# Feed-forward front: biases in a constant feature, bf16 halves, features on partitions, softmax weights on GpSimd, scan matmuls by corner

**Profiler page.** How to read it: one execution, slowest core, us unless ns; L and a number is a source line. 1 busy time by engine, 2 the same in 40 slices (tenths; PEclk the granted TensorE clock), 3 DMA queues, 4 the chain that set the end, 5 groups by cost and what they waited for, 6 DMA issues and landing times. The chain is left out here.

```text
span 2088.9 us, 43299 instructions
## 1 busy us (share of the span) xinstructions
PE 1578.5 (76%) x14133; PEld 1113.4 (53%) x14134; DVE 1187.6 (57%) x2967; ACT 798.9 (38%) x1733; POOL 698.7 (33%) x821
## 2 busy tenths in 40 slices
PE   4588747999999999999999999886760000699990
PEld 4466524565664655646556566555660000599980
DVE  6478654654756647557376564426765111377774
ACT  3467532333433334333243333223561111466760
POOL 0388520130300302104012040221633666477770
PEclk9799856979999999999899989878665555799995
DMA  4590110000000000000000000002000111344438
GB/s 109 63 122 0 54 37 1 1 1 1 2 2 1 2 3 2 1 1 2 3 1 1 1 1 1 1 1 100 1 0 22 42 44 42 100 138 138 140 117 241
DMA packets 106069, 80.30 MB, mean 38 GB/s; under 512 B 11115, under 2 KB 100791, under 8 KB 105285
## 3 DMA queue, kind: packets, MB, share of 16 engines
q1 hardware_dynamic: 88772, 57.31, 11.8%
q0 software_dynamic: 8704, 16.93, 2.3%
q10 hardware_dynamic: 8448, 4.20, 0.7%
HBM read 33.55 MB, written 31.74 MB: 31 GB/s over the span
## 5 line engine op out<-in xcount | busy, mean ns | idle before, releaser
L1255 POOL TENSOR_TENSOR t_b_Rf<-t_b_dtA,t_b_LTM 128x512 f32<-128x512 f32 x32 | 33.3, 1042 | 720.9 <-DVEq L1179 720.9
L1985 POOL DMA_INDIRECT moe_outs<-t_f_yo,t_f_XR x144 | 172.6, 1198 | 78.5 <-issue 57.6
L1894 PE MATMUL PS<-t_IDB,t_f_XR 128*128 128x128 bf16 x288 | 28.3, 222 | 219.0 <-DMA t_f_XR<-moe_rows 218.2
L1832 POOL DMA_INDIRECT moe_rows<-t_d_XR,t_d_pos x128 | 126.0, 984 | 73.5 <-issue 69.5
L1894 PEld LDWEIGHTS PS<-t_IDB,t_f_XR 128*128 128x128 bf16 x288 | 19.3, 99 | 220.1 <-DMA t_f_XR<-moe_rows 220.1
L1909 PE MATMUL PS<-t_f_xT,t_d_wall 128*128 128x256 bf16 x432 | 118.9, 275 | 1.8 <-issue 1.7
L1910 PE MATMUL PS<-t_f_xT,t_d_wall 128*128 128x256 bf16 x432 | 118.4, 274 | 0.0
L1911 PE MATMUL PS<-t_f_xT,t_d_wall 128*128 128x256 bf16 x432 | 118.4, 274 | 0.0
L878 PE MATMUL PS<-t_b_sth,t_b_winh 128*128 128x512 bf16 x288 | 110.0, 382 | 0.0
L879 PE MATMUL PS<-t_b_stl,t_b_winh 128*128 128x512 bf16 x288 | 109.5, 380 | 0.0
L880 PE MATMUL PS<-t_b_sth,t_b_winl 128*128 128x512 bf16 x288 | 109.5, 380 | 0.0
(11 more groups left out here) (383 smaller groups left out, 4848.8 us busy)
## 6 DMA issues: line engine op xcount, KB each, us to landing
t_f_wt<-t_d_wall SPq DMA_DIRECT2D x72, 192.0 KB
moe_rows<-t_a_fill SPq DMA_DIRECT2D x1, 9360.0 KB, 76.0
t_f_XR<-moe_rows SPq DMA_DIRECT2D x72, 130.0 KB, 2.3
t_g_y<-moe_outs SPq DMA_DIRECT2D x32, 256.0 KB, 5.9
t_X<-in_x SPq DMA_DIRECT2D x8, 512.0 KB, 7.3
out_x<-t_X ACTq DMA_DIRECT2D x16, 256.0 KB, 5.9
t_d_w<-in_dw SPq DMA_DIRECT2D x1, 3072.0 KB, 14.6
t_b_WinT<-in_bWin SPq DMA_DIRECT2D x1, 2336.0 KB, 8.1
```

What stands on the lines that cost most here:

```text
L1832: pool.indirect_dma_start(XS, bass.IndirectOffsetOnAxis(pos[:, k, b:b + 1], 0), XR[:, r, k, j, :], None, bounds_check=NT2 * TT2 - 1, oob_i ...
L1985: pool.indirect_dma_start(YS, bass.IndirectOffsetOnAxis(XR[:, r, j, P:P + 1].bitcast(I32), 0), yo[:, r, j, :], None, bounds_check=2 * C["B ...
```

**Starting point.**

| what | value |
|---|---|
| profiled execution | 2090.84 us, span 2088.9 us |
| TensorE (PE) busy | 1578.5 us, 76% |
| VectorE (DVE) busy | 1187.6 us, 57% |
| ScalarE (ACT) busy | 798.9 us, 38% |
| GpSimd (POOL) busy | 698.7 us, 33% |
| 900 to 1000 us, inside `ffn0` | PE 97.42, DVE 64.02, ACT 38.68, POOL 23.09 us busy, granted clock 0.97 |

**Computes.**

```python
fx = (x @ W_fx.T + b_fx).reshape(B, N, H, P).transpose(0, 2, 1, 3)      # H, P, G = 8, 64, 64
xm = (x @ W_x.T + b_x).reshape(B, N, H, P).transpose(0, 2, 1, 3)
sw = softmax((xm @ W_slice.T + b_slice) / temp, axis=-1)
snorm = sw.sum(2)
st = einsum('bhnc,bhng->bhgc', fx, sw) / (snorm + 1e-05)[..., None]
st = st.transpose(0, 2, 1, 3).reshape(B, G, 512)
ot = _hydra(st, ...)          # in-projection, convolution, two-way scan over G, norm, out-projection
out = einsum('bhgc,bhng->bhnc', ot, sw).transpose(0, 2, 1, 3).reshape(B, N, 512)
return out @ out_w.T + out_b
```

**Change tried.** The front now sets the last (128th) feature to a constant 1 (the normalised rows sum to zero, so the weights of feature 127 are folded into the others) and puts the biases in its place. The normalised tile and the softmax weights are split into a high and a low bf16 half. The token sum comes out with features on partitions, beside a sum of the weights broadcast over all partitions by a matmul with ones; ScalarE adds the epsilon, VectorE takes the reciprocal and multiplies. The product of exponentials and inverse sums, and the low half, move to GpSimd. The output product takes bf16 halves too. The scan's 64x64 matmuls are reordered so that consecutive ones go to different corners of the array. Core of the diff:

```diff
@@ TensorE, front @@
-                        pe.transpose(PS[:, 4, 0:P], xn[:, j % 2, 0:P], IDF[:, :]).then_inc(s_tr, 1)
+                        for i in range(2):
+                            last = pe.transpose(psx[:, i * P:(i + 1) * P], xhl[:, j % 4, i, :], IDB[:, :])
-                            pe.matmul(PS[:, 5, :], xnT[:, :], WXS[:, :], start=True, stop=False)
-                            pe.matmul(PS[:, 5, :], ONB[:, :], LBP[:, :], start=False, stop=True).then_inc(s_lg, 1)
+                        pe.matmul(PS[:, 5, :], xnT[:, 0:P], WXh[:, :], start=True, stop=False)
+                        pe.matmul(PS[:, 5, :], xnT[:, 0:P], WXl[:, :], start=False, stop=False)
+                        pe.matmul(PS[:, 5, :], xnT[:, P:], WXh[:, :], start=False, stop=True).then_inc(s_lg, 1)
...
-                                last = pe.matmul(o, sw[:, (j - 1) % 2, c * P:(c + 1) * P], xn[:, (j - 1) % 2, :],
-                                                 start=True, stop=True)
-                                last = pe.transpose(PS[:, 7, c * P:(c + 1) * P], Tn[:, c * P:(c + 1) * P], IDF[:, :])
+                            pe.matmul(PS[:, 6, :], xhl[:, x, 0, :], swb[:, i, 0, :], start=True, stop=False)
+                            pe.matmul(PS[:, 6, :], xhl[:, x, 0, :], swb[:, i, 1, :], start=False, stop=False)
+                            pe.matmul(PS[:, 6, :], xhl[:, x, 1, :], swb[:, i, 0, :], start=False, stop=True)
+                            pe.matmul(PS[:, 7, :], ONB[:, :], swb[:, i, 0, :], start=True, stop=False)
+                            pe.matmul(PS[:, 7, :], ONB[:, :], swb[:, i, 1, :], start=False, stop=True).then_inc(s_T, 1)
...
-                        pe.matmul(PS[:, c, :], BFX[:, c * P:(c + 1) * P], R[:, :], start=False,
-                                  stop=True).then_inc(s_st, 1)
...
@@ TensorE, scan @@
-                            for h in range(HF):
-                                h2 = h % 2
-                                o = PS[64 * h2:64 * h2 + 64, 2 + r, (h // 2) * G:(h // 2 + 1) * G]
-                                for d, Wd in enumerate((Wl, Wu)):
+                        for c in range(KC):
+                            for d, Wd in enumerate((Wl, Wu)):
+                                for r in range(2):
+                                    q = slice(64 * r, 64 * r + 64)
+                                    for h2 in range(2):
+                                        h = 2 * c + h2
+                                        o = PS[64 * h2:64 * h2 + 64, 2 + r, c * G:(c + 1) * G]
...
@@ VectorE, front @@
-                            dve.tensor_tensor(sw[:, i, :].rearrange("p (h g) -> p h g", g=G), e3,
-                                              rZ[:, :].unsqueeze(2).broadcast_to([P, HF, G]), ALU.mult).then_inc(s_sw, 1)
+                            dve.reciprocal(rZ[:, :], Z[:, :]).then_inc(s_rz, 1)
+                        if 2 <= j < GB + 2:
+                            dve.wait_ge(s_rb, b - 1)
+                            dve.reciprocal(RB[:, :], RB[:, :])
+                            dve.drain()
+                            dve.tensor_tensor(TT[:, j - 2, :], PS[:, 6, :], RB[:, :], ALU.mult).then_inc(s_TT, 1)
...
@@ GpSimd, front (new) @@
+                        pool.tensor_tensor(sw[:, :].rearrange("p (h g) -> p h g", g=G),
+                                           E[:, :].rearrange("p (h g) -> p h g", g=G),
+                                           rZ[:, :].unsqueeze(2).broadcast_to([P, HF, G]), ALU.mult).then_inc(s_sw, 1)
+                        pool.tensor_tensor(swb[:, (j - 1) % 2, 1, :], sw[:, :], swb[:, (j - 1) % 2, 0, :],
+                                           ALU.subtract).then_inc(s_swl, 1)
...
@@ ScalarE, front (new) @@
+                            act.activation(RB[:, :], PS[:, 7, :], ACT.Identity, bias=EPS[:, :]).then_inc(s_rb, 1)
...
@@ ScalarE and VectorE, output: all 128 partitions, high half, then low half @@
-                        act.mul(UU[0:64, j % 2, :], PS[0:64, 0, :], R8[0:64, j:j + 1]).then_inc(s_UU, 1)
+                        act.mul(UU[:, j % 2, 0, :], PS[:, j % 2, :], R8[:, j:j + 1]).then_inc(s_UU, 1)
-                            dve.tensor_scalar(UU[64:128, j % 2, :], PS[64:128, 1, :], R8[64:128, j:j + 1],
+                            dve.scalar_tensor_tensor(UU[:, j % 2, 1, :], PS[:, j % 2, :], R8[:, j:j + 1],
+                                                     UU[:, j % 2, 0, :], ALU.mult, ALU.subtract).then_inc(s_UV, 1)
```

More of the change, by code:

```diff
@@ L597, in ffn0 @@
     NG = B // GB
-    NW2 = 18
+    NW2 = 16
     NT = GB // 2
@@ L631, in ffn0 @@
         rt = T("rt", [P, 8])
-        s_w, s_w2, s_w3, s_row = (sem("b_" + x) for x in ("w", "w2", "w3", "row"))
+        s_w, s_w2, s_w3, s_wx = (sem("b_" + x) for x in ("w", "w2", "w3", "wx"))
         s_p0, s_p1, s_p2, s_var, s_std = (sem("b_" + x) for x in ("p0", "p1", "p2", "var", "std"))
@@ L643, in ffn0 @@
             bxc = tile(c2, "b_bxc", [64, 8])
-            row = tile(c2, "b_row", [1, DI])
-            rob = tile(c2, "b_rob", [1, DI], BF16)
+            WxC = tile(c2, "b_WxC", [64, 8 * P])
+            WXS = tile(c2, "b_WXS", [P, DI])
+            WfL = tile(c2, "b_WfL", [P, DI])
+            e127 = tile(c2, "b_e127", [1, P])
+            rob = tile(c2, "b_rob", [1, P], BF16)
             bsl = tile(c2, "b_bsl", [1, G])
@@ L678, in _ @@
             def _(pe):
-                pe.wait_ge(s_w, 96)
+                pe.wait_ge(s_wx, 1)
                 for h in range(HF):
-                    pe.matmul(PS[:, 0, h * G:(h + 1) * G], WxR[:, h * P:(h + 1) * P], WsT[:, :], start=True, stop=True)
-                for h in range(HF):
-                    last = pe.matmul(PS[0:1, 1, h * G:(h + 1) * G], bxc[:, h:h + 1], WsT[:, :], start=True, stop=True)
+                    o = PS[:, 0, h * G:(h + 1) * G]
+                    pe.matmul(o, WxC[:, h * P:(h + 1) * P], WsT[:, :], start=True, stop=False)
+                    last = pe.matmul(o, e127[:, :], bsl[:, :], start=False, stop=True)
                 last.then_inc(s_p0, 1)
@@ L691, in _ @@
                 dve.memset(ON1[:, :], 1.0)
-                dve.wait_ge(s_w, 96)
+                dve.memset(EPS[:, :], 1e-5)
+                dve.memset(e127[:, :], 0.0)
+                dve.drain()
+                dve.memset(e127[:, P - 1:P], 1.0)
+                dve.wait_ge(s_w, 112)
+                wx, wc = (a[:, :].rearrange("p (h d) -> p h d", d=P) for a in (WxR, WxC))
+                dve.tensor_tensor(wc[:, :, 0:P - 1], wx[:, :, 0:P - 1],
+                                  wx[:, :, P - 1].unsqueeze(2).broadcast_to([64, HF, P - 1]), ALU.subtract)
+                dve.tensor_copy(wc[:, :, P - 1], bxc[:, :])
+                dve.drain().then_inc(s_wx, 1)
                 dve.tensor_scalar(rt[:, :], rt[:, :], 1e-6, None, ALU.max)
@@ L729, in _ @@
             def _(pool):
[L731 to L738, removed]
+                pool.wait_ge(s_wx, 1)
+                for k in range(3):
+                    pool.tensor_copy(rob[:, :], obr[:, :])
+                    pool.drain()
+                    pool.tensor_copy(OBP[32 * k:32 * k + 1, :], rob[:, :])
+                    pool.tensor_tensor(obr[:, :], obr[:, :], rob[:, :], ALU.subtract)
+                    pool.drain()
             @block.scalar
@@ L757, in ffn0 @@
         rZ = T("rZ", [P, HF])
[L758 to L763, removed]
+        sw = T("sw", [P, DI])
+        swb = T("swb", [P, 2, 2, DI], BF16)
+        swT = T("swT", [P, 2, GB, 2 * DI], BF16)
+        RB = T("RB", [P, DI])
         TT = T("TT", [P, GB, DI])
-        R = T("R", [64, N])
         sth = T("sth", [P, KC, N], BF16)
@@ new lines, in front @@
+                        pe.wait_ge(s_xl, b + 1)
+                        wait(pe, s_xnT, b)
+                        for i in range(2):
+                            last = pe.transpose(psx[:, i * P:(i + 1) * P], xhl[:, j % 4, i, :], IDB[:, :])
+                        last.then_inc(s_tr, 1)
+                    if p == 1 and j < GB:
+                        pe.wait_ge(s_xnT, b + 1)
+                        wait(pe, s_E, b)
+                        pe.matmul(PS[:, 5, :], xnT[:, 0:P], WXh[:, :], start=True, stop=False)
+                        pe.matmul(PS[:, 5, :], xnT[:, 0:P], WXl[:, :], start=False, stop=False)
+                        pe.matmul(PS[:, 5, :], xnT[:, P:], WXh[:, :], start=False, stop=True).then_inc(s_lg, 1)
@@ L848, in front @@
+                    if p == 1 and 2 <= j < GB + 2:
+                        i = (j - 2) % 2
+                        pe.wait_ge(s_rb, b - 1)
+                        for a in range(2):
+                            for c in range(KC):
+                                last = pe.transpose(psw[:, a * DI + c * P:a * DI + (c + 1) * P],
+                                                    swb[:, i, a, c * P:(c + 1) * P], IDB[:, :])
+                        last.then_inc(s_swt, 1)
                     if p == 2 and j < GB:
@@ L849, in front @@
                         pe.wait_ge(s_nm, b + 1)
```

(172 more changed lines are left out.)

135 lines of the change are left out of this document (47 added, 88 removed).

**Forecast.** VectorE, made heavier by the wide reciprocal, was to bound the scan steps: +37 and +17, against -31 and -11, with some 10 us of stalls, sum +22 to +30; predicted 2112 us, range 2070 to 2160.

**Outcome.** New time over old: 1.051, so slower.

The changed kernel takes 2190.12 us (median of four runs, 2181.43 to 2192.2) against 2081.99 before (median of four here): ratio 1.051, 95% interval 1.045 to 1.057, so about 108 us slower. The direction was forecast, the size was not: 2112 was predicted, with 2160 as the upper end.

The account below looks back on a forecast made before the run.

Parts of the forecast that it names:

- 512 columns should take 3.35 us: VectorE's reciprocal of the 128x512 broadcast sum, per token tile: 6.25 ns per column, so 3.35 us.
- The wide reciprocal decides: Feed-forward stage: VectorE gets heavier by a 3.35 us reciprocal per token tile, giving away about 2.3 us; this decides.
- The way to a faster kernel that was named: Reciprocal costs about 0.7 us, TensorE still bounds, time near 1990 us; chances 0.16 faster, 0.29 within 1%.
- A scan step holds about 10.4 us of VectorE work and with 1.3 us of waits takes 11.6: Overlapped scan step: VectorE work 10.4 us plus waits for scan output and exponentials near 1.3, 1.3 us more than before.
- Some 10 us of stalls around the scan: Stalls around the scan were to add some 10 us to the kernel's time.
- Ordering the scan by corners: TensorE's eight-record scan blocks were to get a quarter to a half shorter, 1 to 2 us per step.
- 28 overlapped scan steps: Scan steps with a front beside them: 1.3 us more on each of 28, +37 us.
- first group's front: The first group's front, a bare chain, was to get about 2.2 us more per tile, +17 us.
- bias products and what hung on them: Per group, four bias products, small transposes and the wait ahead leave TensorE: about 4.5 us, -31 in all.
- last group: The last group, which has no front beside it, was to save 11 us.

**Why the prediction was right in direction and wrong in size.**

The main cause is the reciprocal of a 128x512 tile on VectorE, once per token tile. It takes 3348 ns, 64 times, 214 us in all. Without it the changed kernel takes 1992 us, with it 2190: 198 us, nearly its whole length. Added alone to the kernel before it costs 171 us (2089 to 2260). It costs in two ways, by TensorE's waits and by TensorE's clock, which is lower with it; in the overlapped scans of the changed kernel the two are about equal (below). The rest of the change is good: the kernel before with the corner order alone takes 2026 us, and the changed kernel without the reciprocal some 34 us less by the medians, 48 by the ratios to before (0.975 and 0.952); it leaves the division out, so this is the most that the rebuilt front can be worth.

Point by point:

- "512 columns should take 3.35 us", from 203 ns for 8 columns and 553 for 64: right, it took 3348 ns. The Trainium skill, "VectorE: DVE Perf Modes", section "First, the fixed hardware budget", says that VectorE's reciprocal is an iterative divide with a repeat count of 8. The trace agrees that it is no ordinary pass, with 6.25 ns per column against 1.19 for a product (one every 0.61 us for 512 columns).
- "The wide reciprocal decides": right. The way to a faster kernel that was named (a reciprocal of 0.7 us, like other operations of its width, near 1990 us) was not run; with no reciprocal at all the changed kernel took 1992.
- "A scan step holds about 10.4 us of VectorE work and with 1.3 us of waits takes 11.6": this is the step that failed. It added up VectorE's busy time, credited it with what it gave away, kept the old waits, and left TensorE's clock out, as if it stayed at the 1.00 of the step that was read. VectorE was busy 40.4 us of the 54 that four steps took, about 10.1 each and near the forecast (though the terms named, 8.2 us before, 3.35 more and 2.3 less, give only 9.3), but the waits were 3.4 us and not 1.3. The reciprocal waits for the copied sum of its own token tile, the copy for TensorE's token sum, that for the scan, the scan for `XX`, and `XX` for the reciprocal: a ring, in which VectorE's free time is no slack.
- A second part of that step, as large: the links on TensorE get longer with its clock. Over the seven scans that have a front beside them it was granted 0.77 in the mean, 0.92 before (0.98 to 1.00 in five of them); a token-sum matmul came every 0.43 us in the slow parts, for 0.21. The second step of a scan took 11.7 to 11.9 us, near the forecast, in the five groups where the clock was 0.88 to 0.90 in it, and 14.6 in the two where it was 0.73. Taking the reciprocal out shortened four steps by 13.4 us: 6.7 are waits of TensorE, 6.7 the same matmuls at 0.90 of the clock in place of 0.77. So the sum, though it equals four reciprocals, is not four reciprocals waited for. Added alone to the kernel before, the reciprocal lengthened four steps by 14.9 us, and only 4.0 were waits. Why the clock falls stays open: the kernel before ran two of its seven scans at 0.78 and 0.79 with TensorE busy throughout.
- "Some 10 us of stalls around the scan": the term most undersized. The output stage grew by 5.9 us per group and the in-projection by 4.1 (TensorE's waits there 7.5 us for 1.7 and 5.3 for 0.9), since the reciprocals of the other token tiles stand in front of work that TensorE waits for; with the other two stretches outside the scan it is 62 us over seven groups. Without the reciprocal the in-projection took 33.9 us (33.5 before) and the output 19.4 (21.1 before).
- "Ordering the scan by corners": sized a little low (2.3 us off a step's 4.4 for the 1 to 2 forecast: 64 records of 64x64 now take the 0.94 us that 32 took, and 16 diagonal records the 1.1 us of 8), but given no value in the overlapped steps, since VectorE was to bound them. In the ring it is a link like the others: put back to the old order, the changed kernel takes 2318 us, 128 more, its scans at a clock of 0.70. The Trainium skill, "TensorEngine Tiling (Array Packing)", section "Key Properties", says that different tiles of the array can run matmuls in parallel; the trace agrees (those 64 records in the time of 32).

The terms of the sum against the differences of the two traces, read from TensorE's first starts in each stretch:

| term | predicted, us | measured, us |
|---|---|---|
| 28 overlapped scan steps | +37 | +73 |
| first group's front | +17 | +11 |
| bias products and what hung on them | -31 | -29 |
| last group | -11 | -25 |
| stalls elsewhere in the groups | +10 | +62 |
| sum | +22 | +92 |

Another 6 us of the 99 between the two spans lie ahead of and behind these stretches, and no experiment was made on them. The last group's gain is larger than forecast. The kernel before ran its scan there in 50.3 us at a low clock (0.68); with the corner order alone that scan takes 32.7 us at 0.87, and the group 105.5 us for 123.1. Moving the reciprocal one piece later on VectorE gave 2156.6 us: the place was worth 33 us, and in the scan next to nothing, as TensorE's next token sum then waited 2.76 us for the bank that the state product had still to read.

**What to carry to other kernels.**

Broadcasting a sum by a matmul is cheap here (two matmuls of 0.2 to 0.4 us), dividing by it afterwards is not: a reciprocal costs 6.25 ns per column. The kernel before had its sums spread over 128 partitions and took the reciprocal of four columns (178 ns); a changed kernel that does so ahead of a broadcast was not run. When an engine with free time gets a long instruction, ask which ring the instruction closes: if the engines wait for each other once per step, the free time may be only where the other links run. And look at TensorE's granted clock with every such change: here it was half of the price in the scan. Several changes in one should be timed apart: here two gains, of 54 us and of 34 or more, were buried under one loss of 198.

**What the runs showed of the hardware that was not expected.**

TensorE's clock moved with the change, and the engine's waits in the scan do not explain it. The kernel before was granted 0.98 to 1.00 over five of its seven scans with a front beside them, and 0.78 and 0.79 over the other two, in which TensorE was busy throughout. The changed kernel, with waits of 0.3 to 3.7 us in every step, was granted 0.74 to 0.79; the kernel before with one reciprocal added, with four or five waits in a scan, 0.73 to 0.76. The clock stood at 1.2 and 2.4 GHz in turn. Giving up the corner order cost the changed kernel 128 us, at a scan clock of 0.70; having it brought the kernel before only 54.

The product `Wl` on VectorE, with both inputs in SBUF, fell from 1312 ns to 862 in the mean (640 to 1290 us of both traces), though GpSimd does more than before. At its shortest it takes 0.68 us. Where a GpSimd instruction was under way when it started, it ended 0.55 us after that one: all 20 products of this stretch in the kernel before, and 11 of 12 in the changed one. With the old scan order it started at 934.76, GpSimd's instruction ended at 935.70, and `Wl` at 936.24. Four of the changed kernel's 16 products met no GpSimd instruction; without the reciprocal (640 to 1190 us) none of 19 missed it, and the mean was 1218 ns. So the later start behind the reciprocal lets `Wl` miss GpSimd more often.
